# A transformer layer on eight cores: VectorE operands moved to PSUM, the gate exponentials to ScalarE, two PSUM copies to VectorE

## What was changed

- `G`, the running sum, is taken in one scan over `min(k, 0)` in PSUM and `log(1 + exp(-|k|))` in SBUF. ScalarE makes |k| and writes `min(k, 0)`, with its sign turned, over the turned keys in PSUM; the two VectorE operations that made these are gone, and so is the copy `krawT`.
- The differences of `G` from its value in the middle of a block are no longer formed by VectorE (four `tensor_scalar` operations): ScalarE takes each exponential straight from `G` with that value as its bias, in four exponentials of up to 192 columns in place of two, after two small copies of the middle values. The bound on the exponent becomes a bound on the exponential, and is applied in the products `qg` and `kg` (`qg` in two operations in place of one).
- `linm` is not made any more: the mask is applied inside `lin_bank` in PSUM, and `mix` reads it there. The columns that the mask leaves out are cleared in PSUM once in each unit.
- The key work (maximum, rotary products) and the mixed values `vmix` read the projection in PSUM in place of its copy; `vmix` has two buffers and is made earlier, ahead of the rotary products. The projection of the next unit waits for these reads.
- The copies `krT` and `mT` out of PSUM move from ScalarE to VectorE. `mT` stands behind the next unit's query maximum, query rotary products and key reciprocal, and ahead of the scan.
- In TensorE's order half of the projection `project_kv(u + 1)` moves ahead of the turning of the rotated keys, which now waits for the scan of its unit.

```diff
--- before.py
+++ after.py
@@ -23,7 +24,7 @@
 ROWS = NB * GRP * W // P
 EPS = 1e-5
 GATE_NORM = 16.0
-MOST = 85.0 * GATE_NORM
+MOST = math.exp(85.0)
 FAR = -1.0e30
 BIG = 3.0e38
...
@@ -323,7 +324,8 @@
                 if u == 0:
                     pe.wait_ge(ffn_scaled, 2)
                 else:
-                    pe.wait_ge(kv_copied, u)
+                    pe.wait_ge(k_rotated, u)
+                    pe.wait_ge(vmix_made, u)
                 pe.wait_ge(wkv_in[u % 2], 16 * (u // 2 + 1))
                 for t in tiles:
                     if u == 0:
@@ -339,6 +341,7 @@
                 if u >= 1:
                     pe.wait_ge(kr_copied, u)
+                    pe.wait_ge(summed, u)
                 for t in range(HALVES):
                     i = pe.transpose(kraw_in[:, t * P:(t + 1) * P], kv[u % 2][:, t, 0, :], ident)
                 i.then_inc(kraw_turned, 1)
@@ -365,12 +368,12 @@
             for u in range(UNITS):
                 last = u == UNITS - 1
+                if 0 < u and not last:
+                    project_kv(u + 1, (OWN,))
                 pe.wait_ge(k_roped, u + 1)
-                pe.wait_ge(kraw_copied, u + 1)
+                pe.wait_ge(summed, u + 1)
                 pe.transpose(kr_in[:, W:W + P], rc_k[u % 2][:, PAST, :], ident)
                 pe.transpose(kr_in[:, 0:P], rc_k[u % 2][:, OWN, :], ident).then_inc(kr_turned, 1)
-                if 0 < u and not last:
-                    project_kv(u + 1, (OWN,))
                 pe.wait_ge(q_roped, u + 1)
                 if u >= 1:
@@ -444,13 +447,12 @@
                     output(u - 1, range(GRP - 1, GRP))
                 pe.wait_ge(state_copied, u + 1)
-                pe.wait_ge(lin_masked, u + 1)
                 parts = [lin_bank[:, n * QW // NB:(n + 1) * QW // NB] for n in range(NB)]
                 for n in range(NB):
                     pe.matmul(parts[n], state[:, n, :], qg[:, n, :, :], start=n == 0, stop=False, skip_group_check=True)
                 pe.wait_ge(m_copied, u + 1)
                 pe.wait_ge(vmix_made, u + 1)
-                for n, values in enumerate((vmix[:, :], kv[u % 2][:, OWN, 1, :])):
+                for n, values in enumerate((vmix[u % 2][:, :], kv[u % 2][:, OWN, 1, :])):
                     mm = pe.matmul(parts[n], values, mT[:, 2 * n:2 * n + 2, :], start=False, stop=True,
                                    skip_group_check=True)
                 mm.then_inc(pv_made, 1)
@@ -547,18 +549,40 @@
                                        bias=nmax_k[u % 2][:, t:t + 1], accum_out=esum_k[u % 2][:, t:t + 1])
                 a.then_inc(k_exp, 1)
-            def copy_kraw(u):
+            def bend_gates(u):
+
                 act.wait_ge(kraw_turned, u + 1)
                 if u >= 1:
-                    act.wait_ge(logs_made, u)
-                act.activation(krawT[:, :], kraw_in, ACT.Copy).then_inc(kraw_copied, 1)
+                    act.wait_ge(summed, u)
+                act.activation(lnk[:, :], kraw_in, ACT.Abs).then_inc(abs_made, 1)
+                act.activation(kraw_in, kraw_in, ACT.Relu, scale=-1.0).then_inc(kraw_copied, 1)
             def soften(u):
                 act.wait_ge(abs_made, u + 1)
-                act.activation(lnk[:, :], lnk[:, :], ACT.Exp).then_inc(kexp_made, 1)
+                act.activation(lnk[:, :], lnk[:, :], ACT.Exp, scale=-1.0).then_inc(kexp_made, 1)
                 act.wait_ge(kexp_made, u + 1)
                 act.activation(lnk[:, :], lnk[:, :], ACT.Ln, bias=1.0).then_inc(kln_made, 1)
+
+            def open_gates(u):
+
+                d, m = dec[u % 2], mids[u % 2]
+                at_mids = G[:, P + W // 2 - 1:P + W + W // 2:W]
+                act.wait_ge(summed, u + 1)
+                if u >= 2:
+                    act.wait_ge(state_copied, u - 1)
+                    act.wait_ge(qg_made, u - 1)
+                    act.wait_ge(kg_made, u - 1)
+                act.activation(m[:, 0, :], at_mids, ACT.Copy, scale=-1.0 / GATE_NORM)
+                act.activation(m[:, 1, :], at_mids, ACT.Copy, scale=1.0 / GATE_NORM).then_inc(mids_made, 1)
+                act.wait_ge(mids_made, u + 1)
+                act.activation(d[:, 0:P + W], G[:, 0:P + W], ACT.Exp, scale=1.0 / GATE_NORM, bias=m[:, 0, 0:1])
+                act.activation(d[:, K_OWN], G[:, P:2 * P], ACT.Exp, scale=1.0 / GATE_NORM, bias=m[:, 0, 1:2])
+                for n in range(NB):
+                    block_n = slice(n * W, (n + 1) * W)
+                    a = act.activation(d[:, DQ][:, block_n], G[:, P:2 * P][:, block_n], ACT.Exp,
+                                       scale=-1.0 / GATE_NORM, bias=m[:, 1, n:n + 1])
+                a.then_inc(gates_made, 1)
             def copy_o(u, heads=slice(0, GRP)):
@@ -571,15 +595,14 @@
             copy_kv(0)
             exp_q(0)
-            copy_kraw(0)
+            bend_gates(0)
             exp_k(0)
             soften(0)
             for u in range(UNITS):
                 last = u == UNITS - 1
-                act.wait_ge(kr_turned, u + 1)
+                open_gates(u)
                 if u >= 1:
                     act.wait_ge(scored, u)
-                act.activation(krT[:, :, :].rearrange("p n t -> p (n t)"), kr_in, ACT.Copy).then_inc(kr_copied, 1)
                 if u >= 1 and not last:
                     copy_o(u - 1)
                 act.wait_ge(qr_turned, u + 1)
@@ -590,10 +613,6 @@
                     copy_o(u - 1)
                 if not last:
                     split_wo(u, 0)
-                act.wait_ge(dec_made, u + 1)
-                act.activation(dec[u % 2][:, 0:KEYS], dec[u % 2][:, 0:KEYS], ACT.Exp, scale=-1.0 / GATE_NORM)
-                act.activation(dec[u % 2][:, DQ], dec[u % 2][:, DQ], ACT.Exp, scale=1.0 / GATE_NORM)\
-                   .then_inc(gates_made, 1)
                 if not last:
                     copy_kv(u + 1)
                 else:
@@ -616,7 +635,7 @@
                 act.activation(k2[:, :], k2_in, ACT.Copy).then_inc(k2_copied, 1)
                 if not last:
                     split_wo(u, 2)
-                    copy_kraw(u + 1)
+                    bend_gates(u + 1)
                 act.wait_ge(state_made, u + 1)
                 act.wait_ge(gates_made, u + 1)
                 if u >= 1:
@@ -625,10 +644,6 @@
                 act.activation(state[:, 1, :], state_in, ACT.Copy, scale=dec[u % 2][:, DSTEP]).then_inc(state_copied, 1)
                 if not last:
                     split_wo(u, 3)
-                act.wait_ge(m_turned, u + 1)
-                if u >= 1:
-                    act.wait_ge(pv_made, u)
-                act.activation(mT[:, :, :].rearrange("p r q -> p (r q)"), turn_bank[:, :], ACT.Copy).then_inc(m_copied, 1)
                 if not last:
                     soften(u + 1)
                     exp_q(u + 1)
@@ -740,12 +755,16 @@
             def prepare_k(u):
                 i = u % 2
-                k = kv[i][:, :, 0, :]
+                k = kv_made_in[:, :, 0, :]
                 dve.wait_ge(kv_copied, u + 1)
                 dve.tensor_reduce(nmax_k[i][:, :], k, AX_X, ALU.max, negate=True).then_inc(k_max, 1)
                 if u >= 2:
                     dve.wait_ge(kr_turned, u - 1)
                     dve.wait_ge(k_roped, u - 1)
+                if u >= 2:
+                    dve.wait_ge(pv_made, u - 1)
+                dve.tensor_copy(vmix[i][0:W, :], kv_made_in[0:W, OWN, 1, :])
+                dve.tensor_copy(vmix[i][W:P, :], kv_made_in[W:P, PAST, 1, :]).then_inc(vmix_made, 1)
                 dve.tensor_tensor(rc_k[i][:, :, :], k, cos, ALU.mult)
                 for a, b in ((0, D // 2), (D // 2, 0)):
                     r = dve.tensor_tensor(rs_k[i][:, :, a:a + D // 2], k[:, :, b:b + D // 2], sin[:, :, a:a + D // 2],
@@ -764,43 +783,30 @@
                     dve.wait_ge(k_scaled, u - 1)
                 dve.reciprocal(erec_k[u % 2][:, :], esum_k[u % 2][:, :]).then_inc(k_recip, 1)
-            def bend_gates(u):
+            def sum_gates(u):
                 dve.wait_ge(kraw_copied, u + 1)
-                dve.scalar_tensor_tensor(out=lnk[:, :], in0=krawT[:, :], scalar=-1.0, in1=krawT[:, :],
-                                         op0=ALU.mult, op1=ALU.min).then_inc(abs_made, 1)
-
-            def sum_gates(u):
-
                 dve.wait_ge(kln_made, u + 1)
-                dve.scalar_tensor_tensor(out=lnk[:, :], in0=krawT[:, :], scalar=0.0, in1=lnk[:, :],
-                                         op0=ALU.min, op1=ALU.subtract).then_inc(logs_made, 1)
-                dve.wait_ge(logs_made, u + 1)
-                if u == 0:
-                    dve.wait_ge(ones_made, 1)
-                dve.tensor_tensor_scan(G[:, :], ones[:, 0:1].to_broadcast([P, N]), lnk[:, :], 0.0, ALU.mult, ALU.add)\
-                   .then_inc(summed, 1)
-                dve.wait_ge(summed, u + 1)
-                if u >= 2:
-                    dve.wait_ge(state_copied, u - 1)
-                    dve.wait_ge(qg_made, u - 1)
-                    dve.wait_ge(kg_made, u - 1)
```

(77 more changed lines are left out.)

## The program it belongs to

```python
# x: (4, 256, 512); H, KVH, D, W = 32, 8, 128, 64
q, k, v = x @ Wq, x @ Wk, x @ Wv              # 32 query heads, 8 key and value heads, 4 query heads to one
g = log_sigmoid(k) / 16.0                     # the gate of each channel
o_lin: S = S * exp(g_t) + softmax(k_t) v_t^T; o_t = softmax(q_t) S      # a scan over the 256 tokens
y = sliding_window_attention(rope(q), rope(k), v, window=64)
o = bfloat16(0.5 * y + 0.5 * o_lin) @ Wo
```

## Baseline

| | before |
|---|---|
| time, median of three runs (lowest to highest) | 173.62 us (172.94 to 173.73) |
| profiled execution: its own time | 173.35 us |
| its span on the slowest core (all cores) | 171.5 us (169.1 to 171.5) |
| granted TensorE clock, mean of each core | 0.96 to 0.99 |
| busy: TensorE matmul | 155.1 us (90%) |
| busy: TensorE weight load (beside the matmuls) | 117.2 us (68%) |
| busy: VectorE | 128.0 us (75%) |
| busy: ScalarE | 94.6 us (55%) |
| busy: GpSimd | 84.0 us (49%) |
| DMA queues, share of 16 engines | 41.7% |

### One profiled run, no edit

How to read it: one execution, slowest core, us unless ns; L and a number is a source line. 1 busy time by engine, 2 the same in 40 slices (tenths; PEclk the granted TensorE clock), 3 DMA queues, 4 the chain that set the end, 5 groups by cost and what they waited for, 6 DMA issues and landing times.

```text
span 171.5 us, 2654 instructions; the slowest of 8 cores (169.1 to 171.5 us)
## 1 busy us (share of the span) xinstructions
PE 155.1 (90%) x762; PEld 117.2 (68%) x762; DVE 128.0 (75%) x341; ACT 94.6 (55%) x309; POOL 84.0 (49%) x85
## 2 busy tenths in 40 slices
PE   7569799989859999999999999999999998599993
PEld 7444646768448867875885687679668775488872
DVE  2399076448999499979979997996999699873222
ACT  2015201175866677866867677578667767763110
POOL 1020211055348843884586389538648853891110
PEclk9969879999987999999999999999999999969999
DMA  4899970029951645174518426471500600000001
GB/s 98 221 322 321 325 275 13 6 47 261 371 239 63 204 166 199 46 249 137 231 31 338 155 94 174 195 245 31 216 2 4 204 40 0 0 4 0 0 0 61
DMA packets 5165, 23.95 MB, mean 140 GB/s; under 512 B 704, under 2 KB 1088, under 8 KB 3104
## 3 DMA queue, kind: packets, MB, share of 16 engines
q1 hardware_dynamic: 4752, 23.07, 39.6%
q10 hardware_dynamic: 400, 0.72, 1.8%
HBM read 23.53 MB, written 0.26 MB: 139 GB/s over the span
## 4 chain that ended last, share of the span: by engine, by line
PE 46%; DVE 28%; issue 10%; POOL 6%; DMA 4%; ACT 4%; DVEq 1%; POOLq 0%
PE bank L332 14%; DVE mix L858 6%; PE bank L318 4%; DMA x<-xs_dram 4%; PE bank L454 4%; PE bank L450 3%; PE bank L391 3%; DVE vmix L837 3%; POOL wo_lo L919 3%; PE bank L261 3%; DVE sc L817 2%; PE bank L441 2%; DVE linm L847 2%; PE bank L379 2%; DVE nmax_k L745 1%
## 5 line engine op out<-in xcount | busy, mean ns | idle before, releaser
L919 POOL TENSOR_TENSOR wo_lo<-wo_raw,wo_hi 128x512 fp32r<-128x512 f32 x32 | 41.0, 1294 | 4.2 <-ACT wo_hi L502 3.4
L318 PE MATMUL bank<-wq_raw,xT 128*128 128x512 f32 x64 | 30.2, 594 | 0.0
L332 PE MATMUL bank<-wkv_raw,xT 128*128 128x256 f32 x128 | 30.1, 379 | 0.0
L332 PEld LDWEIGHTS bank<-wkv_raw,xT 128*128 128x128 f32 x128 | 23.2, 190 | 3.0 <-issue 0.5
L897 POOL TENSOR_TENSOR rc_q<-rc_q,rs_q 128x512 f32<-128x512 f32 x8 | 11.4, 1423 | 25.8 <-DVE rs_q L737 25.8
L502 ACT ACTIVATE wo_hi<-wo_raw 128x512 fp32r<-128x512 f32 x32 | 19.8, 625 | 0.0
L858 DVE SCALAR_TENSOR_TENSOR mix<-sc,srec,linm 128x128 f32<-128x128 f32 x32 | 16.2, 564 | 1.7 <-DVE linm L847 1.6
L352 PE MATMUL bank<-wo_hi,o_r 128*128 128x512 f32 x32 | 16.8, 525 | 0.0
L318 PEld LDWEIGHTS bank<-wq_raw,xT 128*128 128x128 f32 x64 | 10.9, 190 | 7.9 <-issue 7.6
L605 ACT ACTIVATE sc<-sc,scmin 128x128 f32<-128x128 f32 x32 | 12.5, 391 | 5.2 <-DVE scmin L817 5.2
L817 DVE CUSTOM_DVE_ANT_0 sc<-bank,cst 128x128 f32<-128x128 f32 x32 | 7.5, 287 | 8.7 <-PE bank L391 8.7
(11 more groups left out here) (118 smaller groups left out, 341.6 us busy)
## 6 DMA issues: line engine op xcount, KB each, us to landing
wq_raw<-wq_dram SPq DMA_DIRECT2D x8, 1024.0 KB, 5.8
wo_raw<-wo_dram SPq DMA_DIRECT2D x8, 1024.0 KB, 6.2
wkv_raw<-wkv_dram SPq DMA_DIRECT2D x8, 512.0 KB, 6.5
effT<-fwT_dram SPq DMA_DIRECT2D x4, 256.0 KB, 9.1
cst<-consts_dram SPq DMA_DIRECT2D x1, 512.0 KB, 14.9
lora_sb<-lora_dram ACTq DMA_DIRECT2D x1, 384.0 KB, 6.4
x<-xs_dram SPq DMA_DIRECT2D x1, 256.0 KB, 6.2
x<-xs_dram ACTq DMA_DIRECT2D x1, 256.0 KB, 9.3
```

What stands on the lines that cost most here:

```text
L318: mm = pe.matmul(q_bank[:, :], xT[:, k, OWN, :], wq_raw[u % QBUF][:, k, :], start=first, stop=last)
L332: mm = pe.matmul(kv_made_in[:, t, :, :], xT[:, k, t, :], wkv_raw[u % 2][:, k, :], start=k == 0, stop=k == KT - 1)
L919: pool.tensor_tensor(wo_lo[g % 2][:, h, :], wo_raw[g % 2][:, h, :], wo_hi[g % 2][:, h, :].bitcast(F32), ALU.subtract).then_inc(wo_lo_made, 1)
```

## Measured

Faster: a run takes 2.8% less time than it did.

The changed kernel takes 168.65 us (median of four runs, 168.26 to 169.12) against 173.56 us (172.94 to 173.73): a ratio of 0.972, 95% interval 0.969 to 0.976, or 4.9 us less. The prediction was 172.5 us, with a range from 169.8 to 175.5.

A forecast was written before the change was run, and what follows sets the result against it. TensorE was taken to set the loop's pace. Minus 1.6 us (`mix` wait), plus 1 us (`mT` copy) and minus 0.5 us (unit 0 and last unit) gave about minus 1.1 us: 172.5 us, range 169.8 to 175.5.

The forecast's parts named there:

- Direction and relief: Faster had 0.50; VectorE's four `mix` products save 1.2 us a unit, `vmix` copy shrinks to a third, `mix` wait goes: minus 1.6 us.
- The ceiling of about 2 us in the loop: In the loop TensorE sets the pace; however much VectorE is relieved, about 2 us, an estimate, can come back.
- Unit 0 and the last unit: Rotated keys wait for the scan, queries for ScalarE's exponentials, but scaled queries come earlier: minus 0.5 us.
- The price of the `mT` copy: Behind VectorE's maximum and rotary products, the copy makes TensorE wait about 0.1 to 0.2 us a unit: plus 1 us.
- The other side: If `mix` stays near 592 ns, `mT` copy about 1 us late in seven units, about 179 us; slower had 0.22.

## Looking back

### Why the forecast was right in direction and too small

The cause of the result: in the kernel before, one of VectorE's four `mix` products (two SBUF inputs) in each unit but the last waited for a 1.3 us instruction of GpSimd and took 1.2 to 1.4 us in place of 0.34, on the stretch from the scores to TensorE's turning of `mix`. Reading one input from PSUM ends this. That part alone, put into the kernel before, took it from 173.66 to 169.21 us, and that part alone, undone in the changed kernel, took it to 175.4 us. The changed kernel took 168.65 us.

- **Direction and relief: the numbers came, the reason for the relief did not.** The forecast gave "faster" one half. It had VectorE's `mix` go from 592 ns to about 288; it went to 342. Four took 2.17 us beside a GpSimd instruction and take 1.12 us beside one now.
- **The ceiling of about 2 us in the loop: the step that failed.** The forecast took TensorE's listed waits between 60 and 150 us (1.6 us for `mix`) for all that the loop could give back. Units 1 to 6 gave 4.0 us, and 3.1 us of it came with `mix` in PSUM alone. The list understates: a matmul's shown duration runs into the next one, so a wait listed with 0.36 us was 0.52 us between starts (0.76 against 0.24). The step after the scores, ahead of the scaled queries, lost another 0.21 us (1.10 us against 0.89) of which the list shows nothing, and the step behind each of the two is lengthened as well (0.17 and 0.16 us against 0.11). The step from one unit to the next shows the whole of it. The lowest period that a run showed is 14.56 us, with GpSimd's low parts cut to 8 columns and TensorE waiting for nothing in the middle units. Against that the kernel before had 0.84 us to give in each of units 2 to 4, where the forecast's ceiling assumed a third of a microsecond. It got back 0.72 (15.40 to 14.68); the other 0.12 is lost again at the products that read `mT`, below.

- **The window also left out waits.** Ahead of it, in unit 0, `mix` was waited for 2.1 us; behind it, in the last unit, 1.4 us on core 0.

- **Unit 0 and the last unit: minus 0.5 us was forecast, minus 1.3 came, out of two larger terms.** The last unit gave 2.4 us. With the gates alone on ScalarE it gave 1.1, with `mix` in PSUM alone nothing. The scaled queries came earlier, as forecast (a wait of 1.3 us is gone), and the queries wait for ScalarE's exponentials, as forecast (1.2 us in place of 0.7). But the wait of 1.4 us for `mix` had another cause there than in the loop: the two `vmix` copies ahead of it took 1.25 us each beside GpSimd. It stayed at 1.5 us with `mix` in PSUM alone and these copies at 1.25 and 1.23 us, and it is 0.1 us with GpSimd's low parts cut, where they take 0.2 us; no run changed the copies alone. Unit 0 cost 1.1 us. The wait of the rotated keys for the scan was foreseen (0.8 us). That the next projection waits for VectorE to read the keys and values in PSUM was put at nothing, and cost 1.5 us there; the `mT` copy cost 1.0 us, and the wait for `mix` gave back 1.6.

- **The price of the `mT` copy: plus 1 us was forecast, about 1.6 came.** The four products that read it take 0.97 us in a middle unit where they took 0.86, 0.11 us, six times, and unit 0 has the 1.0 us. That the 0.11 us comes from the copy is argued from its place; no run moved the copy alone.

- **The other side: the mechanism was right, its size too large.** With `mix` slow again and the copy where it now stands the forecast said 179 us, from a copy about 1 us too late in seven units. It was 175.4 us, with units of 15.6 us and a listed wait for the copy of 0.5 us in units 1 to 6 and 1.0 us in unit 0.

- **VectorE's total work was not the pace.** The gate work moved alone took VectorE from 128.0 to 99.3 us busy in the slowest core and gave 1.7 us (171.92 against 173.66); `mix` moved alone took it to 123.0 and gave 4.4 us.

The half microsecond between `mix` alone and the whole change is the balance of larger terms: against `mix` alone the whole change gains 0.9 us in units 1 to 6 and 2.4 us in the last unit, and loses 1.9 us in unit 0 (25.17 against 23.23 us). How these divide among `vmix`, the order of TensorE and the two copies was not tried.

### What to carry to other kernels

When a mean duration looks too long for its shape, look at the least, the median and the most of that line before believing it: a long tail beside an instruction of another engine is a wait inside the busy time, and moving one operand to PSUM can end it. Judge what a bottleneck engine can get back by the period of the loop, from start to start, over all its units with the first and the last, and not by the waits listed in a window. When work is taken off an engine, ask which of it lies between the two points where the other engine waits; here 5 us of 128 gave most of the gain and 29 us gave a third.

### What the hardware showed that was not expected

The waiting goes both ways. GpSimd's rotary addition had a median of 1.44 us before and 1.27 after, its scaling of the key softmax 0.99 and 0.61, its scaling of the query softmax 1.31 and 1.03 us, with no change to those instructions. In the kernel before the scaling of the query softmax took 1.40 us in units 1 to 4, where the `effT` scaling on VectorE (two SBUF inputs) is under way when it starts, and 1.04 us in units 5 to 7, where there is none. This fits the units of the kernel before, which take 15.40 us with that scaling and 15.04 without; no run took the scaling away.

The granted clock in unit 0 of the changed kernel, after the wait of 1.4 us there, was not the same on all cores (window, us, busy time of five engines, granted clock, DMA share, GB/s), core 0 and then core 5:

```profile
37.50:42.00 4.50, 3.13 (x17) 2.56 (x18) 2.05 (x7) 3.61 (x16) 2.30 (x3) 1.00 0.87 228
```
```profile
37.50:42.00 4.50, 4.21 (x15) 3.49 (x16) 1.53 (x6) 3.49 (x15) 2.30 (x3) 0.65 0.90 253
```

TensorE was at the higher of its two clock levels (2.4 GHz) on core 0 throughout this window, and on core 5 for part of it at the lower one (1.2 GHz). Unit 0 took 26.1 us on cores 4 and 5, where the clock fell, and 25.2 us on cores 1, 2, 3 and 6, where it did not though they had waited as long. Core 5 is the slowest core of that execution.
